# A transformer megakernel: the last four pairs of heads attended by chunks of queries, their projections in one stream, output projections inside the loop

## The chip, the cores and the metric

One Trainium2 chip, 8 cores. Every core runs the same program on its own sequence of the batch of 8. The metric is the device time of the slowest core in microseconds, median of several runs; all times of the trace are of the slowest core of one profiled execution.

## The reference, cut to what matters

Per core the input x has 2048 rows (tokens) of 1024 numbers.

```
q, k, v = x @ wq + wq_b, x @ wk + wk_b, x @ wv + wv_b      # 16 heads of 64
q, k    = rope(q), rope(k)
y       = softmax(q @ k.T / 8) @ v                          # all 2048 keys, per head
x       = layernorm(x + y @ wo + wo_b)
for l in range(2):                                          # windowed layer
    h = shift_token(x); q, k, v = split(h @ wqkv[l])        # 8 heads of 64
    q, k = xpos(l2norm(q) * qs), xpos(l2norm(k) * ks)
    x = x + local_attention(q, k, v, window=512) @ wo[l]
    h = layernorm(shift_token(x)); a, g = split(h @ w1[l] + b1[l])
    x = x + (a * gelu(g)) @ w2[l] + b2[l]
x = layernorm(x + previous x)
```

## The kernel before, in words

A planner (class Plan) writes out an order of steps; the programs of the five engines walk through the same list of steps, each issuing its part, with semaphores between them. The 16 heads of the global attention go as 8 pairs. Stages:

*Load.* Tiles of x are cast and transposed; V of the first four pairs, and Q and K of pair 0, are projected.

*The loop of global attention* (attention, L316; pairs, L338). A chunk is 512 queries of a pair, a unit one tile of 128 keys of a chunk: 8 x 4 x 16 = 512 units, one per step. In a step TensorE issues the scores of its unit (two matmuls of 64 rows, L1037 and L1038, into one of two score buffers), then the segments of projections that the planner put there, then the values of the unit two steps back (two matmuls, L1095, with a row of ones that gives the softmax sums). ScalarE takes one exponential of 128x1024 per unit (L1502), which frees the score buffer for the unit after next. The order of chunks is all four of pair 0, all of pair 1, and so on to pair 5, then (6,0) (6,1) (6,2) (7,0) (7,1) (7,2) (6,3) (7,3).

Beside pair p the planner places the projections of pair p+1 (PAIR_JOBS): for each of the four chunks of columns a K and a Q job of 8 matmuls each (L1140), and for each of these a square sum "s" of one matmul with ones (L1145). Pairs 0 to 2 also have four V jobs of 8 matmuls (L1130). Jobs go first in, first out; their number per step follows a share `want` (60 steps, 42 for pair 7), at most 3 matmuls per step. In PAIR_JOBS the square sum of a projection stands two jobs behind it, but that of Q's last chunk directly behind it. Jobs use two PSUM banks, 6 and 7, in turn; a job is only begun when its bank has been left 2 steps (K, Q) or 1 step before.

A K or Q job is followed by a chain: VectorE rotates it (L1426 times the cosines, L1427 the shuffled copy, L1429 times the sines), GpSimd adds the two (L873, into QT or KT, two buffers each, by parity of the pair) and squares the sum (L878, four buffers); TensorE's square sum waits for that (semaphore P_sq, L1144); VectorE takes its maximum (L1432). From the maxima of all 8 comes a guard for the exponent of the next pair: planner entries G1 (one step behind the last square sum) and G2 (three behind), small operations of VectorE (L1293 to L1303) and ScalarE (L1551, L1553). The first exponential of a pair waits for it, and the first scores of a pair wait for its Q and K.

When a chunk closes, VectorE copies both accumulators (banks 4 and 5) out (L1265) and takes reciprocals of the sums over the next steps (L1282 to L1287), and GpSimd normalises into OT, 6 and 8 steps behind (L914, L921). When a chunk of queries is complete for all eight pairs, closed() queues its 8 output projections "W" (four row tiles, two halves, 8 matmuls each, L1151), 8 steps behind. VectorE adds each to the input row (L1436), takes its statistics (L1438), layer norm follows (L1376, L1378), GpSimd casts the row (L863), and TensorE transposes it in the job "X" (eight transposes, L1166), evicted by VectorE (L1444, L1446). SyncE stores the row and loads the row four tiles on (L735 to L741), and GpSimd adds the output bias to it (L849, L857).

*Behind the loop* (layer, L372) the steps are "wide": up to a whole job per step, four banks, no scores. There the output projections that are left go between the k, q and v projections of window 0 of the windowed layer (L1175, L1179); then its units begin (L1046). GpSimd, on arriving there, first waits for the output projection of tile 11 (L832). The rest (windowed attention, the MLP, and the second layer) isn't touched but for two waits.

*Queues.* GpSimd's queue issues the weights: wqk of pair p+2 when pair p's successor is projected, at unit 3 of each pair (gpsimd_weights, L963), wo in pair 3, and in pair 4 the first windowed layer's QK and V weights (LQK, LV: they overlay V of the pairs that are done). SyncE's queue issues the input rows, the first table TAB[0] behind the values of pair 5 (L728), bias, rows and spills. GpSimd multiplies the scale into the table (gpsimd_fold, L989) at unit 12 of (7,0).

## Time and profile before

| | us |
|---|---|
| median of 3 runs | 2338.34 (2337.79 to 2338.49) |
| profiled execution: span of the slowest core (core 1) | 2338.8 |
| spans of the 8 cores | 2328.5 to 2338.8 |
| loop of global attention, first to last exponential | 109.2 to 778.4 |
| first unit of the windowed layer | 848.8 |

How to read it: the page gives busy time per engine over the whole span; the table of windows gives the same for stretches that one chooses, with the granted clock of TensorE (1.0 is 2.4 GHz, 0.5 is 1.2 GHz); the timeline lists instructions in order of time, with the idle time before one, and what ended it, in brackets; the chain of waits sums those by the instruction that waited and the one waited for. PE is TensorE, DVE is VectorE, ACT is ScalarE, POOL is GpSimd, SP is SyncE.

### The profile page before, as it was taken

What the parts mean: (1) busy time and instruction counts of PE and PEld (TensorE: products, weight loads), DVE (VectorE), ACT (ScalarE), POOL (GpSimd) and SP (SyncE); (2) the same over time, 40 slices, a digit from 0 to 9 for tenths busy, and PEclk for the clock granted to TensorE, in tenths of its full rate; (3) what the DMA queues carried; (4) which work ended last, traced back from release to release, by engine and by line L of the source; (5) the groups of instructions that cost most, each with busy time, mean ns of one, the idle gap of its engine ahead of it and who ended that gap; (6) DMA issues with size and microseconds to landing.
All of it is one profiled execution on the core that took longest, in us unless ns stands there. A gap on an engine that the chain in (4) does not pass through costs nothing.

```text
span 2338.8 us, 33607 instructions; the slowest of 8 cores (2328.5 to 2338.8 us)
## 1 busy us (share of the span) xinstructions
PE 2094.3 (90%) x10320; PEld 852.1 (36%) x10320; DVE 1159.5 (50%) x1791; ACT 1121.9 (48%) x1316; POOL 673.8 (29%) x558
## 2 busy tenths in 40 slices
PE   5899999999979878778899999997777889999998
PEld 2332222222223333333444444443333334444443
DVE  4555665556647767776422221115777642222455
ACT  1288888889876336666311111115666632111100
POOL 2232343333434564420110002217442011000353
PEclk9899999999989889998999999999999899999999
DMA  8200002300012250224472213423023447221343
GB/s 204 55 1 10 10 1 46 64 10 1 19 45 102 97 163 23 77 97 134 121 128 38 45 19 94 141 90 118 25 76 97 135 120 127 37 44 21 117 162 126
DMA packets 51641, 177.68 MB, mean 76 GB/s; under 512 B 6672, under 2 KB 7056, under 8 KB 49040
## 3 DMA queue, kind: packets, MB, share of 16 engines
q1 hardware_dynamic: 36352, 124.15, 15.5%
q0 software_dynamic: 15120, 51.39, 13.0%
q8 instruction: 93, 1.52, 0.3%
q14 instruction: 76, 0.62, 0.1%
HBM read 184.95 MB, written 41.95 MB: 97 GB/s over the span
## 4 chain that ended last, share of the span: by engine, by line
PE 72%; DVE 10%; issue 8%; ACT 4%; DMA 3%; POOL 2%; DVEq 0%; ACTq 0%; SPq 0%; POOLq 0%
PE PS L1218 24%; PE PS L1233 13%; PE PS L1095 9%; PE PS L1037 6%; PE PS L1140 5%; PE PS L1179 3%; PE PS L1130 2%; PE PS L1151 2%; PE PS L1175 2%; DMA ARENA<-x 2%; PE PS L1107 2%; ACT ARENA L1502 1%; PE PS L1185 1%; DVE ARENA L1407 1%; PE PS L1046 1%
## 5 line engine op out<-in xcount | busy, mean ns | idle before, releaser
L1502 ACT ACTIVATE ARENA<-PS,gbias 128x1024 bf16<-128x1024 f32 x512 | 552.4, 1115 | 97.7 <-PE PS L1038 93.7
L1218 PE MATMUL PS<-ARENA 128*128 128x512 bf16 x2688 | 588.9, 382 | 0.0
L1218 PEld LDWEIGHTS PS<-ARENA 128*128 128x128 bf16 x2688 | 264.5, 99 | 319.8 <-issue 8.9
L1326 DVE SCALAR_TENSOR_TENSOR ARENA<-PS,b_s,ARENA 128x512 bf16<-128x512 f32 x168 | 126.0, 750 | 432.8 <-ACT ARENA L1575 432.7
L1575 ACT ACTIVATE ARENA<-PS,b_s 128x512 f32<-128x512 f32 x168 | 115.5, 687 | 438.9 <-PE PS L1218 438.8
L1095 PE MATMUL PS<-ARENA 128*128 128x512 bf16 x1024 | 309.7, 390 | 8.8 <-ACT ARENA L1502 6.9
L1233 PE MATMUL PS<-ARENA 128*128 128x512 bf16 x1408 | 308.2, 380 | 4.4 <-DVE ARENA L1320 4.4
L1037 PE MATMUL PS<-ARENA 64*128 64x512 bf16 x512 | 201.7, 394 | 12.6 <-ACT ARENA L1502 11.1
L1038 PE MATMUL PS<-ARENA 64*128 64x512 bf16 x512 | 202.3, 395 | 0.0
L1233 PEld LDWEIGHTS PS<-ARENA 128*128 128x128 bf16 x1408 | 137.5, 98 | 168.9 <-issue 7.5
L931 POOL DMA_DIRECT2D ARENA<-l_w x36 | 19.0, 528 | 589.9 <-PE PS L1218 589.0
L1513 ACT ACTIVATE ARENA<-PS,lbias 128x1024 bf16<-128x1024 f32 x144 | 154.4, 1087 | 62.0 <-PE PS L1053 61.7
L873 POOL TENSOR_TENSOR ARENA<-ARENA 128x512 bf16<-128x512 f32 x64 | 82.1, 1284 | 339.7 <-DVE ARENA L1429 339.7
L1140 PE MATMUL PS<-ARENA 128*128 128x512 bf16 x512 | 159.0, 390 | 5.3 <-DVE ARENA L1415 4.2
L1179 PE MATMUL PS<-ARENA 128*128 128x512 bf16 x512 | 133.0, 392 | 28.3 <-DVE ARENA L1407 13.2
L1265 DVE COPY ARENA<-PS 128x1024 f32<-128x1024 f32 x64 | 78.3, 1223 | 158.9 <-PE PS L1095 111.9
L890 POOL TENSOR_TENSOR ARENA<-ARENA 128x512 f32<-128x512 f32 x64 | 85.3, 1332 | 225.6 <-DVE ARENA L1407 223.2
L1332 DVE TENSOR_TENSOR ARENA<-PS,ARENA 128x1024 f32<-128x1024 f32 x32 | 39.2, 1224 | 198.3 <-PE PS L1233 180.9
L1557 ACT ACTIVATE rstd<-mv,eps_s 128x1 f32<-128x1 f32 x64 | 18.8, 294 | 241.9 <-DVE mv L1369 241.8
L1037 PEld LDWEIGHTS PS<-ARENA 64*128 64x128 bf16 x512 | 47.5, 93 | 235.9 <-issue 235.8
L1095 PEld LDWEIGHTS PS<-ARENA 128*128 128x128 bf16 x1024 | 90.8, 98 | 116.9 <-issue 43.8
L1287 DVE RECIPROCAL ARENA<-ARENA 128x128 f32<-128x128 f32 x128 | 111.9, 918 | 2.2
(125 smaller groups left out, 2621.2 us busy)
## 6 DMA issues: line engine op xcount, KB each, us to landing
ARENA<-spill_x SPq DMA_DIRECT2D x80, 512.0 KB, 3.9
spill_x<-ARENA SPq DMA_DIRECT2D x64, 512.0 KB, 2.6
ARENA<-l_w POOLq DMA_DIRECT2D x44, 512.0 KB, 5.2
ARENA<-x SPq DMA_DIRECT2D x32, 512.0 KB, 5.3
ARENA<-l_w POOLq DMA_DIRECT2D x44, 256.0 KB, 8.6
ARENA<-xpos SPq DMA_DIRECT2D x8, 1024.0 KB, 7.0
ARENA<-spill_x SPq DMA_DIRECT2D x32, 256.0 KB, 3.1
out<-ARENA SPq DMA_DIRECT2D x16, 512.0 KB, 2.7
```

The lines of the kernel that those rows point to most:

```text
L1037: e.matmul(S[:, 0:512], kt[0:64, i * 128:(i + 1) * 128], q[0:64, :], start=True, stop=True)
L1038: e.matmul(S[:, 512:1024], kt[64:128, i * 128:(i + 1) * 128], q[64:128, :], start=True, stop=True).then_inc(s.T_qk, 1)
L1095: k = e.matmul(bank(4 + h), m.V[a][i][:, 64 * h:64 * h + 128], P[:, h * 512:(h + 1) * 512], start=first, stop=final)
L1140: k = e.matmul(out, m.WQK[a % 2][:, c * 256 + col:c * 256 + col + 128], m.XW[b][:, c, :], start=c == 0, stop=c == 7)
L1179: k = e.matmul(out, m.LQK[:, col:col + 128], m.XW[a][:, c, :], start=c == 0, stop=c == 7)
L1218: k = e.matmul(bank(2 * p + ag), m.W1[cc % 4][:, c * 256 + ag * 128:c * 256 + ag * 128 + 128], m.XW[b][:, c, :], start=c == 0, stop=c == 7)
L1233: k = e.matmul(bank(2 * (t % 3) + h), m.H2[t // 4][cc][:, (t % 4) * 128:(t % 4 + 1) * 128], m.W2[:, cc * D + h * 512:cc * D + (h + 1) * 51 ...
L1287: e.reciprocal(r, r).then_inc(s.V_rc, 1)
L1326: e.scalar_tensor_tensor(m.H2[b][cc], bank(2 * mlp_pair(i)[0]), b1c[:, cc:cc + 1], m.GL[i % 3], ALU.add, ALU.mult).then_inc(s.V_h2, 1)
L1502: e.activation(exps(u), bank(2 * (u % 2), 2), AF.Exp, bias=gbias[a % 2][:, b:b + 1], scale=GSCALE).then_inc(s.S_exp, 1)
L1513: e.activation(exps(u).rearrange("p (h t) -> p h t", h=2)[:, :, 0:width], bank(2 * (u % 2), 2).rearrange("p (h t) -> p h t", h=2)[:, :, 0: ...
L1575: e.activation(m.GL[i % 3], bank(2 * mlp_pair(i)[0] + 1), AF.Gelu, bias=b1c[:, NHC + cc:NHC + cc + 1]).then_inc(s.S_gel, 1)
```

## The change

Pairs 0 to 3 (SWEPT) are attended as before; pairs 4 to 7 then go by chunks of queries: (4,0) (5,0) (6,0) (7,0) (4,1) ... (7,3). The projections of pairs 1 to 7 and the 12 V jobs are pushed at once, 600 matmuls in all, each square sum directly behind its projection in the queue, V jobs between those of pairs 1 and 2. `want` gives 120 of them within 61 steps of each of the first two pairs, then 360 over 167 steps; afterwards a step may take 1 or 2 matmuls in turn. A new test, squared(), lets a square sum go at the earliest 4 steps behind its projection, and K of a pair only once its buffer is free. A square sum that may go is placed in the other bank, ahead of the projection that is open. Banks are taken by which was left first. Jobs are numbered anew by the order in which they end.

The pairs in flight need four buffers for Q and K: two lie where they were, two over V of the first pairs. So LQK is loaded in two halves, each when the buffers under it are done with, and TAB[0] by GpSimd's queue in (6,3); its fold is at unit 8 of (7,3), and a normalisation behind it waits for it. The weights of pairs 3 to 7 are issued when Q of the pair two before is done. The guards have a buffer per pair. The core of the diff:

```diff
@@ -160,8 +160,10 @@
 
 MM = {"V": 8, "K": 8, "Q": 8, "s": 1, "W": 8, "X": 8, "v": 8, "k": 8, "q": 8, "o": 4, "h": 8, "Y": 8}
 
-PAIR_JOBS = [("K", 0), ("K", 1), ("K", 2), ("s", 4), ("K", 3), ("s", 5), ("Q", 0), ("s", 6), ("Q", 1), ("s", 7),
-             ("Q", 2), ("s", 0), ("Q", 3), ("s", 1), ("s", 2), ("s", 3)]
+SWEPT = 4
+
+QK_BUF = (0, 1, 0, 1, 2, 0, 3, 1)
+
 LAYER_TILES = [[(4, 0, 0, 512)], [(5, 128, 0, 384), (7, 384, 384, 128)], [(6, 256, 0, 256), (1, 0, 256, 256)],
                [(3, 0, 0, 512)], [(2, 0, 0, 384), (0, 0, 384, 128)]]
 
@@ -191,14 +193,25 @@
         self.attention()
         self.layer(0)
         self.layer(1)
+        self.renumber()
         self.index = {j: g for g, j in enumerate(self.jobs)}
+
+    def renumber(self):
+
+        order = [g for st in self.steps for g in st.done]
+        at = {g: k for k, g in enumerate(order)}
+        self.jobs = [self.jobs[g] for g in order]
+        self.banks = [self.banks[g] for g in order]
+        for st in self.steps:
+            st.segs = [(at[g], m0, m1) for g, m0, m1 in st.segs]
+            st.done = [at[g] for g in st.done]
 
     def bank(self, job):
 
         if self.wide:
             self.turn = (self.turn + 1) % 4
             return 4 + self.turn
-        return 13 - max(6, self.banks[-1]) if self.banks else 6
+        return 6 if self.left.get(6, -2) <= self.left.get(7, -2) else 7
 
     def now(self):
         return len(self.steps)
@@ -211,9 +224,19 @@
         s = Step()
         now = self.now()
         s.tr, s.qk, s.mlp, s.w2, s.nk = tr, qk, mlp, w2, nk
+        if self.open is not None and qk is not None and not self.wide:
+            other = 13 - self.banks[self.open[0]]
+            i = next((i for i, (_, job) in enumerate(self.queue) if job[0] == "s" and self.squared(job)), None)
+            if i is not None and self.left.get(other, -2) + 1 <= now:
+                s.segs.append((len(self.jobs), 0, 1))
+                s.done.append(len(self.jobs))
+                self.jobs.append(self.queue.pop(i)[1])
+                self.banks.append(other)
+                self.left[other] = now + 1
+                mm -= 1
         while mm > 0:
             if self.open is None:
-                i = next((i for i, (ready, _) in enumerate(self.queue) if ready <= now), None)
+                i = next((i for i, (ready, job) in enumerate(self.queue) if ready <= now and self.squared(job)), None)
                 if i is None or (len(s.done) > 1 and not self.wide):
 
                     break
@@ -231,6 +254,7 @@
             mm -= 2 if self.jobs[g][0] in "hX" else m1 - m0
             if m1 == end:
                 s.done.append(g)
+                self.left[self.banks[g]] = now + (2 if self.jobs[g][0] in "KQ" else 1)
                 self.open = None
             else:
                 self.open[1] = m1
@@ -252,13 +276,21 @@
         self.steps.append(s)
         for g in s.done:
             self.ended[self.jobs[g]] = now
-            self.left[self.banks[g]] = now + (2 if self.jobs[g][0] in "KQ" else 1)
             self.follow(self.jobs[g], now)
         for u in s.av:
             if self.units[u][-1]:
                 self.closed(self.units[u][0], now)
         return s
 
+    def squared(self, job):
+
+        kind, l, a, b = job
+        if kind == "K" and a > 0:
+            return a in self.free
+        if kind != "s" or a == 0:
+            return True
+        return self.ended.get(("K", 0, a, b - 4) if b >= 4 else ("Q", 0, a, b), self.now()) + 4 <= self.now()
+
     def mm_left(self):
         return sum(2 if j[0] in "hX" else MM[j[0]] for _, j in self.queue) + (self.open[2] - self.open[1] if self.open else 0)
 
@@ -268,6 +300,7 @@
         if kind == "s" and b == 3:
             self.later[now + 1].append(("G1", 0, a))
             self.later[now + 3].append(("G2", 0, a))
+            self.ended[("G2", a)] = now + 3
         elif kind == "W" and b == 1:
             self.later[now + 1].append(("L1", 0, a))
             self.lns.append((now + 3, 0, a, "X"))
@@ -314,41 +347,36 @@
             self.step(8)
 
     def attention(self):
-        for p in range(NP - 2):
-            if p < 4:
-                for t in range(4 * p + 4, min(4 * p + 8, NT)):
-                    self.push("V", 0, t, 1)
-            for kind, c in PAIR_JOBS:
-                self.push(kind, 0, p + 1, c)
-            self.pairs([(p, j) for j in range(4)], 60, 3)
-
-        for kind, c in PAIR_JOBS:
-            self.push(kind, 0, NP - 1, c)
-        self.pairs([(6, 0), (6, 1), (6, 2)], 42, 3)
-        for p, j in ((7, 0), (7, 1), (7, 2), (6, 3), (7, 3)):
+
+        tiles = iter(range(4, NT))
+        for p in range(1, NP):
+            for c in range(8):
+                kind, c4 = ("K", c) if c < 4 else ("Q", c - 4)
+                self.push(kind, 0, p, c4)
+                self.push("s", 0, p, c4 + (4 if kind == "K" else 0))
+                if p < 3 and c >= 2:
+                    self.push("V", 0, next(tiles), 1)
+        order = [(p, j) for p in range(SWEPT) for j in range(4)] + [(p, j) for j in range(4) for p in range(SWEPT, NP)]
+        total, given, s = self.mm_left(), 0, 0
+        done = {2: (0, 3), 3: (1, 3), 4: (1, 3), 5: (2, 3), 6: (2, 3), 7: (3, 3)}
+        for p, j in order:
+            self.free = [a for a in range(NP) if a < 2 or done[a] in order[:order.index((p, j))]]
             n = len(self.chunks)
             self.chunks.append(("g", 0, p, j))
             for kt in range(NT):
                 u = len(self.units)
                 self.units.append((n, kt, kt == 0, kt == NT - 1))
-                self.step(3, qk=u)
+                if given < total:
+                    want = 120 * (s // 64) + -(-120 * min(s % 64 + 1, 61) // 61) if s < 128 else 240 + -(-360 * (s - 127) // 167)
+                    self.step(min(3, want - given), qk=u)
+                    given = total - self.mm_left()
+                else:
+                    self.step(1 + s % 2, qk=u)
+                s += 1
+            if (p, j) in ((0, 3), (1, 3), (2, 3), (3, 3), (4, 0), (5, 0), (6, 0)):
+                assert ("G2", p + 1) in self.ended, (p, j)
         while self.pend:
             self.step(8)
-
-    def pairs(self, chunks, steps, most):
-
-        total = self.mm_left()
...
-        m.QT = [at(115 + 8 * i, T, BF16) for i in range(2)]
-        m.KT = [at(119 + 8 * i, T, BF16) for i in range(2)]
+        m.QT = [at(k, T, BF16) for k in (115, 123, 35, 43)]
+        m.KT = [at(k, T, BF16) for k in (119, 127, 39, 47)]
         m.WV = [at(131 + 8 * i, NF * 512, BF16) for i in range(2)]
...
-            e.wait_ge(s.T_av, 384)
-            e.dma_start(out=m.TAB[0], in_=dins["xpos"][0]).then_inc(s.D_tab0, 16)
             job_done(e, "Q", 0, NP - 1, 3)
...
                             e.tensor_tensor(m.XR[t], m.XR[t], m.BO, ALU.add).then_inc(s.P_xr, xr.up())
-                    if kind == "g" and a == NP - 1 and b == 0 and i == 12:
+                    if kind == "g" and a == SWEPT + 1 and b == 3 and i == 1:
+
+                        e.wait_ge(s.T_qk, units_of[n])
+                        e.dma_start(out=m.LQK[:, 0:4 * D], in_=dins["l0_wqk"][:, 0:4 * D]).then_inc(s.D_lw, 16)
+                    if kind == "g" and a == NP - 2 and b == 3 and i == 3:
+
+                        e.wait_ge(s.T_av, valued[units_of[n]])
+                        e.dma_start(out=m.TAB[0], in_=dins["xpos"][0]).then_inc(s.D_tabp, 16)
+                    if kind == "g" and a == NP - 1 and b == 3 and i == 1:
+
+                        e.wait_ge(s.T_qk, units_of[n])
+                        e.dma_start(out=m.LQK[:, 4 * D:8 * D], in_=dins["l0_wqk"][:, 4 * D:8 * D]).then_inc(s.D_lw, 16)
+                    if kind == "g" and a == NP - 1 and b == 3 and i == 8:
                         gpsimd_fold(e, 0, 0)
+                        tabs = 2
                     if kind == "l" and b == 0 and i == 0 and a < NW - 1 and (l, a + 1) not in folded:
                         folded.append((l, a + 1))
                         gpsimd_fold(e, l, a + 1)
...
+                        if kind == "Q" and b == 3 and 0 < a < NP - 2:
+                            job_done(e, "Q", 0, a, 3)
+                            e.dma_start(out=m.WQK[a % 2], in_=dins["wqk"][a + 2]).then_inc(D_qk[a % 2], 16)
...
+                        if tabs:
+                            e.wait_ge(s.P_tab, tabs)
...
-            if p + 2 < NP:
+            if p == 0:
                 job_done(e, "Q", 0, p, 3)
                 e.dma_start(out=m.WQK[p % 2], in_=dins["wqk"][p + 2]).then_inc(D_qk[p % 2], 16)
             if p == 3:
@@ -970,7 +1018,6 @@
                 e.dma_start(out=m.WO, in_=dins["wo"]).then_inc(s.D_wo, 16)
             if p == 4:
                 e.wait_ge(s.T_av, 256)
-                e.dma_start(out=m.LQK, in_=dins["l0_wqk"]).then_inc(s.D_lw, 16)
                 e.dma_start(out=m.LV, in_=dins["l0_wv"]).then_inc(s.D_lw, 16)
 
...
```

Left out are renamed indices, the buffers of the guards, the semaphore D_tabp of the first table, the second while loop of attention and the wait for three pieces (48) of D_lw instead of two.

## Rows read from the trace of the kernel before

**Rows 1.** The page, part 1: busy time of each engine, its share, and its instructions.

```profile
PE 2094.3 (90%) x10320; PEld 852.1 (36%) x10320; DVE 1159.5 (50%) x1791; ACT 1121.9 (48%) x1316; POOL 673.8 (29%) x558
```

**Rows 2.** The table of windows over the stages: length, busy time (instructions) of each engine, clock, DMA.

```profile
109.20:191.80 82.60, 79.09 (x352) 23.24 (x353) 44.08 (x83) 69.71 (x67) 26.59 (x23) 0.96 0.03 5
...
592.10:662.70 70.60, 61.23 (x265) 17.41 (x264) 47.24 (x67) 52.43 (x52) 35.52 (x26) 0.92 0.15 53
...
701.40:778.40 77.00, 72.58 (x379) 26.21 (x378) 56.42 (x93) 55.69 (x64) 32.79 (x21) 1.00 0.31 106
778.40:848.80 70.40, 55.17 (x261) 24.68 (x259) 55.46 (x101) 13.12 (x26) 39.26 (x37) 0.83 0.25 89
```

**Rows 3.** The timeline of TensorE: start, length, line, operation, names, form; count of those merged.

```profile
502.11 0.39 PE L1037 MATMUL PS<-ARENA 64*128 64x512 bf16 x1
...
502.97 0.39 PE L1037 MATMUL PS<-ARENA 64*128 64x512 bf16 x1
...
775.17 0.39 PE L1037 MATMUL PS<-ARENA 64*128 64x512 bf16 x1
...
776.68 0.39 PE L1037 MATMUL PS<-ARENA 64*128 64x512 bf16 x1
...
778.31 0.61 PE L1166 MATMUL PS<-ident_s,ARENA 128*128 128x128 bf16 x8
```

**Rows 4.** The table of windows over single chunks of 16 units, columns as in rows 2.

```profile
212.00:232.10 20.10, 19.95 (x93) 6.10 (x92) 11.28 (x20) 17.55 (x16) 7.09 (x6) 1.00 0.00 1
252.00:274.30 22.30, 20.05 (x86) 5.56 (x85) 15.77 (x28) 17.31 (x18) 10.03 (x9) 0.92 0.11 17
...
412.20:435.10 22.90, 18.84 (x80) 5.04 (x79) 14.38 (x25) 17.48 (x19) 7.72 (x7) 0.93 0.14 24
...
662.70:680.20 17.50, 15.60 (x66) 3.83 (x64) 5.46 (x7) 16.32 (x17) 5.63 (x4) 0.95 0.00 1
```

**Rows 5.** The timeline at the end of pair 5: Q's last projection and its square sum.

```profile
578.94 0.39 PE L1140 MATMUL PS<-ARENA 128*128 128x512 bf16 x1
...
580.78 0.65 DVE L1426 SCALAR_TENSOR_TENSOR ARENA<-PS,bqk_s,ARENA 128x512 f32<-128x512 f32 x1
...
585.66 0.38 PE L1145 MATMUL PS<-ARENA,ones_s 128*128 128x512 bf16 x1 [2.96 <-POOL ARENA L878]
...
586.15 0.69 DVE L1432 TENSOR_REDUCE mx<-PS 128x1 f32<-128x512 f32 x1 [2.02 <-PE PS L1145]
```

**Rows 6.** The chain of waits: who waited for whom, total us, times, longest.

```profile
PE PS L1145 <- POOL ARENA L878: 18.3, 7, 3.0
```

**Rows 7.** The timeline behind the projection of K, chunk 0, of pair 1.

```profile
137.29 0.39 PE L1140 MATMUL PS<-ARENA 128*128 128x512 bf16 x1
...
137.85 0.75 DVE L1426 SCALAR_TENSOR_TENSOR ARENA<-PS,bqk_s,ARENA 128x512 f32<-128x512 f32 x1 [0.31 <-PE PS L1140]
...
140.27 1.25 POOL L873 TENSOR_TENSOR ARENA<-ARENA 128x512 bf16<-128x512 f32 x1 [42.94 <-DVE ARENA L1429]
...
141.66 1.04 POOL L878 TENSOR_TENSOR ARENA<-ARENA 128x512 bf16<-128x512 bf16 x1
...
142.24 0.39 PE L1140 MATMUL PS<-ARENA 128*128 128x512 bf16 x1
```

**Rows 8.** The timeline of TensorE behind the loop.

```profile
785.20 6.41 PE L1151 MATMUL PS<-ARENA 128*128 128x512 bf16 x16 [3.19 <-DVE ARENA L1265]
...
801.97 1.44 PE L1151 MATMUL PS<-ARENA 128*128 128x512 bf16 x3 [3.00 <-POOL ARENA L921]
```

**Rows 9.** Groups of instructions from 778.4 to 848.8: count, busy us, mean ns, idle before.

```profile
L1436 DVE TENSOR_TENSOR ARENA<-PS,ARENA 128x512 f32<-128x512 f32 x14 | 9.5, 676 | 9.8 <-PE PS L1151 9.8
...
L1378 DVE TENSOR_SCALAR ARENA<-ARENA,rstd,nmr 128x1024 f32<-128x1024 f32 x8 | 7.4, 924 | 0.9
...
L1444 DVE COPY ARENA<-PS 128x512 bf16<-128x512 bf16 x8 | 3.3, 416 | 2.1 <-PE PS L1166 2.0
```

**Rows 10.** The issue of the QK weights of the first windowed layer, from issue to landing.

```profile
DMA to landing us min/median/max: 18.5/18.5/18.5
```

29 lines of the change are left out of this document (11 added, 18 removed), and 2 rows, old and new, of the table PSB.

## Prediction

> **What bounds the kernel now.** The page comes first: TensorE is busy in 2094.3 of 2338.8 us [rows 1], so time can only come from work that leaves it or from its waits. The table of windows, cut at the ends of stages, then says where it waits. The loop of 512 units of global attention runs from 109.2 to 778.4 us, 669.2 us. While pair 0 is attended (64 units) it takes 82.6 us, 79.1 of them busy; pair 6's first three chunks take 70.6 with 61.2 busy; the 48 units with output projections 77.0 with 72.6 busy; and the 70.4 us between the last exponential and the first unit of the windowed layer have only 55.2 busy, at a granted clock of 0.83 (1.0 is 2.4 GHz, 0.5 is 1.2) [rows 2].
>
> The timeline prices a unit. With no projection matmul a unit of scores and values takes TensorE 0.86 us, with three 1.51, and eight transposes are 0.61 [rows 3]; that is 0.216 for a matmul. ScalarE's exponential holds a unit to about 1.07, and a chunk of 16 units without projections takes 17.5 us, 1.094 each [rows 4]. So with fewer than one matmul per unit ScalarE bounds, above it TensorE. The chunk at 212.0 with 28 matmuls took 20.1 where 16 x 0.86 + 28 x 0.216 = 19.8: 0.3 to 0.4 goes at each change of chunk. The last chunk of a pair is different: 22.3 us at 252.0 with 20 matmuls (18.1 by the same sum), 22.9 at 412.2 with 14 (about 17.3 by ScalarE) [rows 4]. The timeline shows why: the square sum of Q's last chunk comes right behind its projection and waits 2.96 us for GpSimd's square [rows 5]. The chain of waits has 18.3 us in 7 such waits [rows 6], and the exponentials, the guard of the next pair and the lower clock behind the stall add as much again. Summed over the pairs: 3 x 4.2 + 3 x 5.6 + 13 (pair 7, where 29.9 us went into one chunk) = 42 us.
>
> **The change, part by part.** *Square sums later.* The planner now lets a square sum go at the earliest 4 steps after its K or Q, and in this dense stream the next projection is open then, so it goes at exactly 4. The 42 us above go. But the chain has a price that is the same in every unhurried case. The last matmul of K's first chunk starts at 137.29; VectorE starts at 137.85, GpSimd's sum at 140.27, its square at 141.66 for 1.04, so the square is there at 142.70, 5.02 behind the matmul's end at 137.68. The place behind the scores four units later is 142.24, where the old order has another job [rows 7]. With the 0.15 us that a semaphore takes (VectorE started 0.17 behind the matmul's end), a square sum put there starts at 142.85: 0.61 us late, with TensorE, which works in order, standing still behind it. Steps of 0, 3 and 3 matmuls between give nearly the same distance (0.86 + 2 x 1.51 against 3 x 1.29 = 3.87 both), steps of 1, 0, 3 give 0.4 less, 3, 2, 2 give 0.2 more; I take 0.67 on average. On top comes what VectorE is late: where the square sum and the next projection's end fall into the same step, the maximum (0.69 [rows 5]) goes ahead of the rotation, 0.3 to 0.5 us; where a chunk's copy or reciprocals lie ahead, more (the projection of 578.94 was taken up at 580.78, 1.27 late [rows 5]). In the old order most were on time, at a lower rate. I take 0.3 on average, so 0.95 x 56 square sums = 53 us. Bounds: 0 (windows longer than I count), 1.5 x 56 = 84.
>
> *One stream, at another pace.* 600 matmuls (7 pairs x 72, 12 V tiles x 8) are given by unit 294: 120 per 64 units for two pairs, then 360 over 167. TensorE bounds both. 128 x (0.86 + 1.875 x 0.216) = 161.9 us. 166 x (0.86 + 2.169 x 0.216) = 220.5.
>
> *Output projections in the loop.* Chunks 0 to 3 of queries of pairs 4 to 7 close at units 320, 384, 448 and 512, so the 192 matmuls of three chunks and some 12 groups of eight transposes fit into the last 218 units at 1.5 per unit. Of these 144 carry them: 144 x (0.86 + 1.5 x 0.216) + 12 x 0.18 for the transposes, which the planner counts as two matmuls = 172.7. The other 74 stay with ScalarE: 74 x 1.094 = 81.0. Changes of chunk: 27 x 0.4 = 11, and 4.5 for waits beside output projections (the old 48 units with three at a time took 77.0 [rows 2] where 48 x 1.51 and the changes make 73.7; the pace is now half, over three times as many).
>
> Loop: 161.9 + 220.5 + 172.7 + 81.0 + 11 + 4.5 = 651.6; with 53 of new waits and 1 for the guards of pairs 1 and 2, whose last square sum still comes only 4 units before they are used, 705.6. Before 669.2: **36 us more.**
>
> *Behind the loop.* Before, 105 matmuls of output projection and 8 transposes are left after the last unit; after, 64 and about 4. VectorE is busy in 55.5 of those 70.4 us [rows 2] and is the late one: the copy of the last chunk held TensorE 3.19 us, after which 16 matmuls ran at 0.40 each, and GpSimd's normalisation, queued behind its wait for the output projection of tile 11, held it 3.00 more [rows 8]. Six evictions fewer are 6 x 0.68 and as much again for their statistics, four tiles of layer norm 4 x 0.92 and, by my estimate, 0.7 each of small operations, four transposed tiles 4 x 2 x 0.42 [rows 9]: 18 us of VectorE. The wait for tile 11 is fulfilled on arrival. So 70.4 becomes 55.5 - 18 = 37.5 of VectorE plus 9 of waits: 46.5, **24 us less**. Bounds: 12 (only TensorE's 41 matmuls and the 3.0) and 34.
>
> *Moved loads and adds.* The first table goes from SyncE's queue to GpSimd's, and the first layer's QK weights go in two halves, the second at unit 497. The whole took 18.5 us to land [rows 10]; half of it, 9 us, is there before unit 512, 17 us later: 0. The Trainium skill, page "SBUF — State Buffer", section "SBUF: two separate sides", speaks against it: descriptors of a DMA issued on GpSimd's queue are held up while VectorE has the port that they share. By that rule the half waits behind a few VectorE copies; no row of this trace shows it. The rows give 0, the rule up to a few us. What is queued behind these waits on GpSimd's queue is a square or a normalisation; the waits (units passed, pairs closed) are fulfilled when it reaches them. The table fold moves to unit 504, two operations of a GpSimd that was busy in 32.8 of the last 77.0 us [rows 2], and the four adds of input and bias come at unit 310, where no guard of a next pair is open: 0, and if GpSimd were late there, the normalisation of a chunk would be, for which nothing waits within 8 units.
>
> **Sum.** 2338.8 + 36 - 24 = 2350.8 by the profiled execution, which lies 0.5 above the median of the runs: 2350.
>
> **Rivals.** *A, the forecast:* the four-unit distance is too short, every projection pays; 2336 to 2368. For it: rows 7, which need no assumption about the load. Chance 0.50.
> *B, half of it:* the windows are longer or VectorE earlier than I think, 25 us of waits instead of 53: 2322 (2315 to 2336). For it: changes of chunk lengthen some windows. Chance 0.24.
> *C, faster, the waits are gone:* the distance of four units reaches the chain. It decides from 5.2 us between a projection's end and its square sum's place; then 651.6 + 1 in the loop and 24 behind it: 2338.8 - 16.6 - 24 = 2298. Against it: the longest distance that the unit prices allow at this pace is 4.9 us. Chance 0.14.
> *D, slower still:* in the dense stretch VectorE falls behind and each wait is 1.5 us, or the region behind the loop keeps its length for another reason (the second table's load waits for the last layer norm as before): 2370 to 2385. Chance 0.09.
> *E, the second half of the weights is late*, by the port's rule: the first K of the layer waits some 5 us, 2355. Chance 0.03; the change otherwise does what it says, since the planner fixes the order.
>
> **How the numbers follow.** A change within 0.2% (4.7 us) can't be told from none. A holds 2336 to 2343 with a fifth of its chance. Faster: C 0.14, most of B 0.19 = 0.33. Same: 0.10 of A, 0.05 of B = 0.15. Slower: 0.40 + 0.09 + 0.03 = 0.52. The range leaves out the ends of C and D: 2304 to 2370; A alone would be 2336 to 2368. The predicted time is A's.
>
> **What would show it.** Right: square sums waiting for GpSimd's square in some 50 places, of 0.3 to 1.5 us each, where before 7 waited; no exponential late by 4 us at a new pair; loop end near 815 (before 778.4); the first unit of the windowed layer some 46 us behind it; chunks between units 128 and 294 of 25 us. Wrong: square sums that start without a wait (then C), or a region behind the loop that is still 65 us or longer (then D), or TensorE waiting for VectorE's evictions ahead of projections rather than at square sums.

## The result, and the profile after

The changed kernel takes **2419.58 us** (2419.18 to 2419.79), against 2338.41 beside it on the same chip: 1.0327 times the time of before, 95% interval 1.0294 to 1.0360. It is slower, as forecast, by 81 us where 12 were forecast; the range ended at 2370. By the ratio it is 76 us. Some executions of a version run slower, with the cores of a die at a lower granted clock; the ratios leave them out, the medians below may hold some, so where the two differ the ratio counts.

The page of the changed kernel (its line numbers are those of the changed file: scores L1084 and L1085, values L1142, V jobs L1177, K and Q L1187, square sums L1192, output projections L1198, exponential L1549, the guard's VectorE part L1340 to L1347 and ScalarE part L1598):

```profile
span 2417.6 us, 33608 instructions; the slowest of 8 cores (2400.1 to 2417.6 us)
PE 2100.7 (87%) x10320; PEld 851.6 (35%) x10320; DVE 1169.4 (48%) x1791; ACT 1123.5 (46%) x1316; POOL 674.7 (28%) x560
```

TensorE is busy for 6 us more than before [rows 1]; the other 72 us are waits. The table of windows, first the whole loop, then four stretches: the first pair, units 192 to 256 in the dense stream, the last 64 units, and the region behind the loop.

```profile
core 4: us, PE busy (x) PEld busy (x) DVE busy (x) ACT busy (x) POOL busy (x), PEclk, DMA share, GB/s
112.60:858.30 745.70, 643.47 (x2926) 194.49 (x2926) 423.12 (x699) 560.78 (x550) 265.74 (x214) 0.96 0.13 33
```
```profile
112.60:201.60 89.00, 79.70 (x367) 24.74 (x368) 45.23 (x91) 70.46 (x67) 26.48 (x23) 1.00 0.04 7
396.20:511.60 115.40, 91.73 (x395) 27.94 (x394) 74.67 (x116) 70.72 (x69) 48.64 (x43) 0.93 0.17 28
776.40:858.30 81.90, 73.40 (x351) 21.97 (x350) 41.89 (x65) 69.78 (x73) 27.89 (x21) 0.98 0.33 91
858.30:904.30 46.00, 36.00 (x170) 15.58 (x170) 35.25 (x62) 11.65 (x21) 22.39 (x28) 0.96 0.06 24
```

The loop grew from 669.2 to 745.7 us, +76.5 where the forecast had +36. The stretch behind it shrank from 70.4 to 46.0, as forecast (46.5). In the dense stretch TensorE is idle in 24 of 115 us. The chain of waits, TensorE's rows in the loop (us in total, times, longest):

```profile
PE PS L1084 <- ACT ARENA L1549: 49.4, 22, 6.0
PE PS L1192 <- POOL ARENA L921: 30.3, 40, 1.9
PE PS L1187 <- DVE mx L1479: 12.7, 8, 2.4
```

Row 2 is the wait of the forecast: square sums for GpSimd's square, 40 of them, 0.76 us each. It is not the largest. Row 1 is: TensorE can't write the next scores because the exponential before them has not run, 22 times and up to 6.0 us. Most of it lies in two stretches. The first, from 293 to 594 us, holds the guards of pairs 3 to 7; the second, from there to the end of the loop, has no guard but nine waits of ScalarE at layer norms. TensorE's waits in each:

```profile
PE PS L1084 <- ACT ARENA L1549: 23.2, 5, 6.0
```
```profile
PE PS L1084 <- ACT ARENA L1549: 19.2, 13, 4.1
```

Row 3 of the table above is a K or Q whose bank still holds a square sum that VectorE has not reduced.

The timeline shows what holds the exponential. These are units 198 and 199: the first rows are the rotation of a K chunk, then a reciprocal of the chunk that has just closed, then the guard of pair 4.

```profile
408.89 0.65 DVE L1473 SCALAR_TENSOR_TENSOR ARENA<-PS,bqk_s,ARENA 128x512 f32<-128x512 f32 x1
...
410.29 0.75 DVE L1476 SCALAR_TENSOR_TENSOR ARENA<-ARENA,bqk_s 128x512 f32<-128x512 f32 x1
...
410.96 0.95 DVE L1334 RECIPROCAL ARENA<-ARENA 128x128 f32<-128x128 f32 x1
...
411.82 0.10 DVE L1340 TENSOR_REDUCE mk_s<-mx 128x1 f32<-128x4 f32 x1
...
413.77 1.11 DVE L1347 TENSOR_TENSOR gc<-gprod,gsw 128x4 f32<-128x4 f32 x1
414.98 0.30 ACT L1598 ACTIVATE gc<-gc,tiny_s 128x4 f32<-128x4 f32 x1 [5.67 <-DVE gc L1347]
415.37 0.20 ACT L1600 ACTIVATE gc<-gc 128x4 f32<-128x4 f32 x1
415.51 1.12 ACT L1549 ACTIVATE ARENA<-PS,gbias 128x1024 bf16<-128x1024 f32 x1
```

ScalarE's part of the guard stands in its queue one step behind the last square sum. It waits 5.67 us there for VectorE, and the exponentials of the pair that is being attended, which have nothing to do with this guard, stand behind it. The scores of the unit after next need the buffer that such an exponential frees, so TensorE stops too. Pair 4's own first unit is 57 units away. The chain of waits has this in 7 places beside pair 0's (25.0 us, ahead of the loop), and the same form of wait at the layer norms inside the loop:

```profile
ACT gc L1598 <- DVE gc L1347: 53.4, 8, 25.0
...
ACT rstd L1604 <- DVE mv L1416: 17.2, 9, 3.8
```

That is 28.4 us beside pair 0's, and 17.2, of ScalarE's waits, which come back in the 49.4 of TensorE. Neither is new in kind. The loop of the kernel before has one wait of 4.5 us for a guard (pair 7's; 21.8 are again pair 0's, ahead of the loop), and 9.0 us in 5 places at layer norms:

```profile
ACT gc L1551 <- DVE gc L1300: 26.3, 2, 21.8
```

Behind the loop, the first unit of the windowed layer comes at 904.3 (before 848.8), but twelve units of the layer, from its first exponential to its thirteenth, take 68.3 us instead of 53.4. The timeline of GpSimd and SyncE:

```profile
908.12 1.04 POOL L906 CAST ARENA<-ARENA 128x1024 bf16<-128x1024 f32 x1 [0.74 <-DVE ARENA L1425]
916.31 3.10 POOL L1042 TENSOR_SCALAR ARENA<-ARENA,sc 128x512 f32<-128x512 f32 x2 [7.15 <-DMA ARENA<-xpos]
```
```profile
908.48 1.15 SPq L785 DMA_DIRECT2D ARENA<-xpos  x2
```

SyncE issues tables 1 and 2 behind the last layer norm, now 4 us after the first unit where it was 0.5 before it; GpSimd waits 7.15 us to fold them, and TensorE stands still for 10.9 us (its longest wait in this stretch was 5.3 before, at another job).

**Where the 75 us are.** Means over the 8 cores, each stretch between the same instructions of both kernels:

| stretch | before | after | difference |
|---|---|---|---|
| start to first exponential | 107.0 | 111.6 | +4.6 |
| loop | 669.0 | 744.0 | +75.0 |
| last exponential to the first of the layer | 70.1 | 47.4 | -22.7 |
| first 12 units of the layer | 53.3 | 67.1 | +13.8 |
| on to the MLP | 195.4 | 198.6 | +3.2 |
| rest | 1239.5 | 1240.2 | +0.7 |

Of the rest, 3.0 more in the second layer's attention stand against 2.7 less ahead of it.

### The profile page after: what moved, and what is told of

It reads as the page before. It is cut to its first block, busy times and chain, and to the rows that moved or that the text cites. A ratio compares the mean times of both kernels' runs of the same rounds, so it can differ in the third digit from the quotient of the medians.

```text
span 2417.6 us, 33608 instructions; the slowest of 8 cores (2400.1 to 2417.6 us)
## 1 busy us (share of the span) xinstructions
PE 2100.7 (87%) x10320; PEld 851.6 (35%) x10320; DVE 1169.4 (48%) x1791; ACT 1123.5 (46%) x1316; POOL 674.7 (28%) x560
## 3 DMA queue, kind: packets, MB, share of 16 engines
q0 software_dynamic: 15408, 52.44, 12.7%
## 4 chain that ended last, share of the span: by engine, by line
PE 63%; DVE 16%; issue 9%; POOL 5%; ACT 4%; DMA 3%; DVEq 1%; POOLq 0%; ACTq 0%; SPq 0%
PE PS L1265 23%; PE PS L1280 13%; PE PS L1142 5%; PE PS L1084 4%; PE PS L1187 3%; PE PS L1198 2%; PE PS L1226 2%; PE PS L1222 2%; POOL ARENA L916 2%; DVE ARENA L1474 2%; PE PS L1177 2%; PE PS L1232 2%; POOL ARENA L921 1%; DVE ARENA L1473 1%; PE PS L1154 1%
## 5 line engine op out<-in xcount | busy, mean ns | idle before, releaser
L1549 ACT ACTIVATE ARENA<-PS,gbias 128x1024 bf16<-128x1024 f32 x512 | 552.5, 1116 | 139.2 <-PE PS L1085 135.9
L1142 PE MATMUL PS<-ARENA 128*128 128x512 bf16 x1024 | 309.8, 390 | 4.3 <-issue 1.1
L1084 PE MATMUL PS<-ARENA 64*128 64x512 bf16 x512 | 202.2, 396 | 51.8 <-ACT ARENA L1549 49.4
L1085 PE MATMUL PS<-ARENA 64*128 64x512 bf16 x512 | 203.2, 397 | 0.0
L1187 PE MATMUL PS<-ARENA 128*128 128x512 bf16 x512 | 151.4, 396 | 17.6 <-DVE mx L1479 12.7
L1084 PEld LDWEIGHTS PS<-ARENA 64*128 64x128 bf16 x512 | 47.4, 93 | 276.2 <-issue 276.2
L1142 PEld LDWEIGHTS PS<-ARENA 128*128 128x128 bf16 x1024 | 90.8, 99 | 122.3 <-issue 46.2
```

What stands on the lines that cost most here:

```text
L1084: e.matmul(S[:, 0:512], kt[0:64, i * 128:(i + 1) * 128], q[0:64, :], start=True, stop=True)
L1085: e.matmul(S[:, 512:1024], kt[64:128, i * 128:(i + 1) * 128], q[64:128, :], start=True, stop=True).then_inc(s.T_qk, 1)
L1142: k = e.matmul(bank(4 + h), m.V[a][i][:, 64 * h:64 * h + 128], P[:, h * 512:(h + 1) * 512], start=first, stop=final)
L1187: k = e.matmul(out, m.WQK[a % 2][:, c * 256 + col:c * 256 + col + 128], m.XW[b][:, c, :], start=c == 0, stop=c == 7)
L1549: e.activation(exps(u), bank(2 * (u % 2), 2), AF.Exp, bias=gbias[a][:, b:b + 1], scale=GSCALE).then_inc(s.S_exp, 1)
```

## The experiments

A few runs change several things at once; each says which. Times are compared with the kernel before on the same chip.

**1. Square sums two units later.** Only the distance changes.

```diff
-        return self.ended.get(...) + 4 <= self.now()
+        return self.ended.get(...) + 6 <= self.now()
```

> The changed kernel with one number altered: a square sum may go 6 steps behind its projection instead of 4. The places of all projections shift a little, since the two banks now free in turn (no step without a matmul between units 128 and 290). Theory 1 (too short a distance): the 37 us in which TensorE waits at square sums for GpSimd's square go, and most of the 14 us in which the next projection waits for VectorE's maximum: 40 to 50 us faster than the changed kernel, near 2375. Theory 2 (VectorE is simply overloaded in the dense stretch, so the wait comes back at another place): under 15 us faster. Theory 3 (the guard in ScalarE's queue is the main cost): the stalls of 4 to 6 us at the guards stay as they are.

Measured: 2369.0, ratio 1.0130 (1.0110 to 1.0150): 46 us less by the ratios, 50 by the medians. The loop went from 745.7 to 700.3. The plan then has the square sums 6 to 8 units behind, most of them 7. Its rows:

```profile
PE PS L1084 <- ACT ARENA L1549: 42.1, 21, 6.0
PE PS L1187 <- DVE mx L1479: 6.6, 8, 1.7
PE PS L1192 <- POOL ARENA L921: 1.5, 1, 1.5
```

So the distance of four units cost 46 to 50 us, but not all of it at the square sums: their waits fell by 28.8 (30.3 to 1.5), those of K and Q by 6.1, those for exponentials by 7.3; the rest isn't settled. The guards' stalls of up to 6.0 us stayed.

**2. ScalarE's part of the guard later,** by four units for pairs 3 to 6 and two for pair 7; VectorE's part ahead of it stays where it is, and its last operation, which needs ScalarE's result, follows one unit behind. Of the edit, for these pairs:

```diff
             self.later[now + 1].append(("G1", 0, a))
-            self.later[now + 3].append(("G2", 0, a))
+            self.later[now + late - 1].append(("GA", 0, a))
+            self.later[now + late].append(("G2", 0, a))
...
-                    if what == "G1":
+                    if what == "GA":
                         e.wait_ge(s.V_g, 6 * b + 5)
```

> The changed kernel with ScalarE's part of the guard (two small operations) 4 steps later for pairs 3 to 6 and 2 later for pair 7, and VectorE's last operation one step behind it; nothing else moves. Theory 3 (ScalarE stands in order behind the guard's wait, and the exponentials and TensorE with it): five stalls of 3 to 6 us go, 20 to 25 us faster than the changed kernel, near 2397. Theory 2 (VectorE overloaded): TensorE then waits at square sums and banks instead, under 8 us faster.

Measured: 2397.2, ratio 1.0248 (1.0223 to 1.0273), loop 726.1: 18 us less by the ratios, 22 by the medians, for two small activations moved in a queue. This is the wait that the forecast did not have. TensorE's rows:

```profile
PE PS L1194 <- POOL ARENA L923: 37.1, 46, 1.9
PE PS L1086 <- ACT ARENA L1551: 29.5, 17, 4.3
```

The waits for exponentials fell by 19.9 (from 49.4), and 6.8 of that came back at the square sums (from 30.3).

**3. Both.**

> Both edits together. Theories 1 and 3 add: 60 to 75 us faster than the changed kernel, 2345 to 2360, that is about where the forecast had the changed kernel with no wait at all in the loop plus what the windowed layer loses behind it. Theory 2: under 25 us faster.

Measured: 2354.0, ratio 1.0069 (1.0050 to 1.0089), loop 677.4. By the ratios the two together give 60 us, where the sum of each alone is 65 (66 and 73 by the medians). TensorE's waits in this loop, against the rows above:

```profile
PE PS L1086 <- ACT ARENA L1551: 24.9, 18, 3.9
PE PS L1189 <- DVE mx L1481: 7.0, 9, 1.7
```
```profile
PE PS L1194 <- POOL ARENA L923: 1.5, 1, 1.5
```

Of 40 waits for GpSimd's square one is left.

**4. The change's planner in the order of before.** One stream with square sums at 6 units and late guards, but chunks as in the kernel before, and a gentler pace: 390 matmuls by unit 244, the rest by 420 (1.60, then 1.19 per unit), V jobs spread over four pairs. Output projections come at 3 per unit again, and the output weights are loaded a pair later.

```diff
+        order = [(p, j) for p in range(6) for j in range(4)] + [(6, 0), (6, 1), (6, 2), (7, 0), (7, 1), (7, 2), (6, 3), (7, 3)]
+        pace = [(0, 0), (244, 390), (420, 600)]
```

> The change without its order of chunks: the chunks go as before the change, one stream of projections at 1.60 matmuls per unit up to unit 244 and 1.19 from there to 420, square sums 6 steps behind, guards late for every pair, the load of the output weights at (4,0). If the stalls at the ends of pairs (42 us in the old trace) go and nothing comes for them, 35 to 45 us faster than the kernel before, 2293 to 2303. If one stream at an even pace is no better than the old one, 2330 to 2345.

Measured: 2346.0, ratio 1.0043 (1.0022 to 1.0063): 43 us above the first expectation, and next to the second (an even pace is no better). The loop took 660.9. The rows of its waits name a part of what was missed:

```profile
PE PS L1195 <- DVE mx L1487: 15.6, 10, 2.6
```
```profile
PE PS L1206 <- DVE ARENA L1501: 6.3, 4, 2.4
```

Ten projections began in a bank whose square sum had just been placed, and output projections in a bank that VectorE was still evicting. The new bank() picks the bank that was left first; where both were left at the same step it takes bank 6, even if the last job went there. The plan of the changed kernel has two successive jobs in one bank 6 times in the load stage, 52 times in the loop and 15 times in the layers; the plan of before never has.

**5. The tie of banks alone,** on the changed kernel.

```diff
-        return 6 if self.left.get(6, -2) <= self.left.get(7, -2) else 7
+        a, b = self.left.get(6, -2), self.left.get(7, -2)
+        return 6 if a < b or (a == b and self.banks and self.banks[-1] == 7) else 7
```

> The changed kernel; only where both job banks were left at the same step, the one not used by the last job is taken. Theory: the 8 starts of K or Q that waited 14.5 us in all for VectorE's maximum of a square sum just placed in the same bank go: 2419.6 less 10 to 15, about 2407. Rival: VectorE is behind as a whole, and what waited at the start of a projection waits at the next square sum instead: 2416 to 2420.

Measured: 2398.8, ratio 1.0251 (1.0236 to 1.0266), 18 us less by the ratios. The size was somewhat above the theory's and the place was another. In the loop the waits of K and Q for the maximum fell only from 12.7 to 5.9. By the means over the cores the loop gave 3.6, the start 4.0, the first 12 units of the layer 2.7, and the attention stages behind them 3.8 and 4.0. The plan then has no pair of jobs in one bank outside the loop, and still 44 in it, where the square sum is put in the other bank by a rule of its own. So nearly all of the 4.6 us at the start and the 6 us in the attention of the two layers, which no step of the forecast touches, are this one line.

**6. Tables 1 and 2 ahead of the last layer norm,** on the changed kernel.

```diff
+                if t == NT - 1:
+                    job_done(e, "W", 0, 15, 1)
+                    e.wait_ge(s.P_xr, 16)
+                    for w in (1, 2):
+                        e.dma_start(out=m.TAB[w], in_=dins["xpos"][w]).then_inc(D_tab[w], 16)
                 e.wait_ge(s.V_ln, ln_index(0, t) + 1)
```

> The changed kernel; SyncE issues the two loads of tables 1 and 2 ahead of its wait for the layer norm of tile 15, as soon as their buffers are free (output projection of tile 15 and GpSimd's last add). Theory: the 10.9 us gap of TensorE behind the first unit of the windowed layer comes from these loads; it shrinks to the 5.3 us of before or less: 2419.6 less 5 to 11, about 2412. Rival: the folds on GpSimd are late for their own sake (its queue, not the loads), no change: 2419.

Measured: 2417.3, ratio 1.0333 (1.0318 to 1.0348): no difference that can be told from the 1.0327 of the changed kernel. In the profile GpSimd's wait went from 7.15 to 3.7 us and TensorE's gap from 10.9 to 7.5, and the first 12 units from 67.1 to 63.9 (means); the loads were issued at 907.0, still only 0.9 ahead of the first unit, since they overlay buffers that the last output projection uses. The loads are a part of the 13.8 us, a small one.

**7. On the kernel before: the last square sum of each pair alone** 5 units behind its projection; the pace is 55 and 39 units instead of 60 and 42, so that the last one still ends within its pair. The test in the planner:

```diff
+        if kind != "s" or a == 0 or b != 3:
+            return True
+        return self.ended.get(("Q", 0, a, b), self.now()) + 5 <= self.now()
```

> The kernel before with one edit: the square sum of Q's last chunk of each pair is placed at least 5 units behind its projection (the pace is 55 and 39 units instead of 60 and 42, so that it still ends in its pair). Theory (as in the prediction): this square sum alone costs 42 us in 7 places, so the time is 2338.4 less 35 to 42, 2297 to 2303, with no wait of the square sum for GpSimd above 1 us and the last chunk of a pair near 18 us. Rival: VectorE and the guard are what is late at a pair's end, and the wait only moves to the first exponential of the next pair: 2325 to 2338.

Measured: 2353.1, ratio 1.0056 (1.0039 to 1.0072): slower by 13 us, and the theory, a term of the forecast, falls; the denser pace is in this too. TensorE's waits in its loop:

```profile
PE PS L1044 <- ACT ARENA L1509: 29.4, 16, 6.0
PE PS L1102 <- ACT ARENA L1509: 9.6, 15, 1.1
PE PS L1147 <- DVE ARENA L1434: 7.0, 7, 1.7
PE PS L1152 <- POOL ARENA L885: 6.0, 7, 1.4
PE PS L1152 <- DVE ARENA L1434: 3.6, 3, 1.2
```

The 18.3 us at the square sums [rows 6] became 6.0 and 3.6 more for VectorE's rotation. In their place the exponentials wait for the guard; the kernel before had this row instead of the first:

```profile
PE PS L1037 <- ACT ARENA L1502: 11.1, 8, 3.9
```

ScalarE's waits for the guard in this loop are 16.4 us in 7 places (38.3 less pair 0's 21.9), against one of 4.5 before. The row, and the timeline at one of them:

```profile
ACT gc L1558 <- DVE gc L1307: 38.3, 8, 21.9
```
```profile
438.73 0.30 ACT L1558 ACTIVATE gc<-gc,tiny_s 128x4 f32<-128x4 f32 x1 [2.52 <-DVE gc L1307]
```

So in the kernel before, it seems, the stall at the square sum gave VectorE time to catch up before the guard. Without it the guard is exposed, here too in front of another pair's exponentials (pair 4's guard at unit 249, seven units before pair 4).

**8. The same, with ScalarE's part of the guard 2 units later.**

> The kernel before with the last square sum 5 units behind its projection as in the last such run, which was slower (2353.1), and ScalarE's part of the guard 2 units later. Theory: the stall at the square sum had covered the guard; with the sum moved, the exponentials waited for the guard instead (31.9 us of excess in 16 places, against 12.5). So with the guard later as well most of that goes: 2353 less 15 to 25, 2328 to 2338. Rival: the denser end of each pair (three matmuls a unit) costs it, and the guard is not it: 2348 to 2353.

Measured: 2334.1, ratio 0.9980 (0.9967 to 0.9992), 18 us less than run 7. That decides against the denser pace as the main cost of run 7. The row of waits for the exponential fell from 29.4 to 15.9 us. The loop takes 663.7 by the means (669.0 before). So of the "42 us" that the forecast put down to the last square sums, moving them gives 5, with the guard moved too and the pace that this needed.

**9. Run 4 with the tie broken, the tables first, and ScalarE's part of a layer norm two units later in the loop.**

```diff
             self.later[now + 1].append(("L1", 0, a))
-            self.lns.append((now + 3, 0, a, "X"))
+            self.later[now + (3 if a < 12 else 1)].append(("LA", 0, a))
+            self.lns.append((now + (5 if a < 12 else 3), 0, a, "X"))
```

> The one-stream planner in the chunk order of before (square sums at 6 units, guards late), which took 2346.0, now with the tie of banks broken as in d1, tables 1 and 2 loaded ahead of the last layer norm, and ScalarE's part of a layer norm inside the loop two units later. Theory: the 18 us of K and Q starts that waited for VectorE's maximum and some 8 us at output projections go: 2312 to 2325, the loop at about 635. Rival: VectorE's backlog is the cause and the bank only where it shows: 2335 to 2346.

Measured: **2309.0, ratio 0.9864 (0.9848 to 0.9881)**: faster than both kernels, by more than was expected. Three things differ from run 4 at once; of these the tie and the tables were also run alone (5 and 6), the layer norms weren't. The windows of its loop and the stretch behind it:

```profile
core 2: us, PE busy (x) PEld busy (x) DVE busy (x) ACT busy (x) POOL busy (x), PEclk, DMA share, GB/s
108.20:751.00 642.80, 603.94 (x2789) 186.55 (x2846) 398.28 (x664) 558.53 (x543) 251.06 (x205) 1.00 0.13 32
751.00:817.50 66.50, 51.80 (x252) 22.89 (x256) 55.06 (x98) 13.70 (x29) 39.92 (x38) 0.90 0.29 99
```

With few stalls left the granted clock of the loop is 1.00 (0.97 before, 0.96 in the changed kernel). By record a matmul takes 216.5 ns (603.94 / 2789) where it took 219.8 before (625.58 / 2846; some records are missing here).

**10. The change's own order and pace with all five repairs** (square sums, guards, tie, tables, layer norms).

> The changed kernel with its order of chunks, its pace and its stream as they are, and five repairs together: square sums at 6 units, ScalarE's part of the guards later, the tie of banks broken, tables 1 and 2 loaded ahead, ScalarE's part of a layer norm inside the loop two units later. The first two alone gave 2354.0. The tie gave 18 on the changed kernel, the tables 2, the layer norms wait about 15 in the loop: 2354 less 25 to 35, 2319 to 2329, which is 9 to 19 below the kernel before. If the dense stream (2.2 matmuls per unit over 167 units) has a cost of its own, 2335 or more.

Measured: 2320.1, ratio 0.9924 (0.9901 to 0.9946). By the ratios the five repairs give back 94 us, more than the 76 that the change cost (99 and 81 by the medians).

**11 and 12. Milder forms of the order,** with the repairs: six or five pairs swept, so that the last projections are due later and the stream is thinner.

```diff
-SWEPT = 4
+SWEPT = 6
+        pace = [(0, 0), (244, 390), (386, 600)]
```

> As the version in the old order that took 2309.0, with pairs 0 to 5 swept and only pairs 6 and 7 by chunks of queries, and with the pace eased so that projections end by unit 386 and output projections come 2 or 3 to a unit. Theory: three chunks of output projections inside the loop take 19 to 23 us from behind it, as the change did, and put some 10 of them into the loop, which ScalarE bounds elsewhere: 2295 to 2304. Rival: the denser loop brings back waits of the same size: 2309.

> The same with pairs 0 to 4 swept and pairs 5, 6 and 7 by chunks of queries (needs the projections of pair 7 by unit 340, so a denser stream, and leaves the output projections at 1.75 a unit). Theory: same matmuls as with six pairs swept, some more excess in the denser stretch: 2297 to 2308. Rival: the density is the cost, 2315 or more.

Measured: 2340.6, ratio 1.0001 (0.9986 to 1.0016), and 2339.5, ratio 1.0012 (1.0001 to 1.0024): both missed. Against run 9, by the means: the loop is 669.8 and 676.2 instead of 643.1, the stretch behind it 59.2 and 55.1 instead of 66.1, the first 12 units of the layer 62.3 and 60.9 instead of 52.3. So the gain behind the loop is 7 and 11 us, not 19 to 23, and the first 12 units take as much back. In the loop, with six pairs swept, GpSimd's timeline shows one reason at 672 to 686 us, where TensorE's output projection waits 8.5 us for a normalisation (L981):

```profile
671.79 1.16 POOL L918 CAST ARENA<-ARENA 128x1024 bf16<-128x1024 f32 x1 [1.61 <-DVE ARENA L1437]
679.66 2.34 POOL L912 TENSOR_TENSOR ARENA<-ARENA 128x1024 f32<-128x1024 f32 x1 [6.71 <-DMA ARENA<-x]
681.95 1.26 POOL L972 TENSOR_TENSOR ARENA<-ARENA 64x512 bf16<-64x512 f32 x1
683.16 1.03 POOL L918 CAST ARENA<-ARENA 128x1024 bf16<-128x1024 f32 x1
684.34 1.26 POOL L981 TENSOR_TENSOR ARENA<-ARENA 64x512 bf16<-64x512 f32 x1
```

GpSimd stands 6.71 us for an input row to be loaded; the normalisation that the next output projections need is queued behind it. A second such stall, 8.2 us, follows at the next chunk of queries; together they are 16.7 of the 27 us.

**13, 14 and 15. The addition to that row 3 units later,** in runs 11, 12 and 10.

```diff
-                            added.setdefault(now + (6 if t < 7 else 3), []).append(t + 4)
+                            added.setdefault(now + (6 if t < 12 else 3), []).append(t + 4)
```

> Six pairs swept, as the run that took 2340.6, with GpSimd's addition of the output bias to the next input row placed 6 units behind the cast of the row before it also for tiles 7 to 11 (it was 3). Theory: there the two stalls of TensorE of 8.5 and 8.2 us come from GpSimd, which stands waiting for the row to be loaded with the normalisation of a chunk queued behind that wait; with the addition later they go: 2340.6 less 14 to 20, 2321 to 2327. Rival: the row's load is as late again and GpSimd still stands there: 2336 to 2341.

> Five pairs swept, as the run that took 2339.5, with the same edit. Same theory: its stalls at chunk ends of 5.9 and 8.2 us and the one of 3.5 us at a transpose go: 2322 to 2330. Rival: 2336 to 2340.

> The changed kernel with five repairs, which took 2320.1, and the same edit. There only 5 us of TensorE's waits come from that wait, at one transpose: 2320.1 less 3 to 6, about 2316. Together with the two others it shows whether the order of the change, once its waits are gone, is worth anything against the order of before with the same repairs (2309.0): if all three stay above 2312, it is not.

Measured: 2334.7, ratio 0.9989 (0.9969 to 1.0010); 2334.7, ratio 0.9973 (0.9962 to 0.9984); ratio 0.9915 (0.9892 to 0.9939), which is no difference to run 10. By the ratios run 13 gained 3 us on run 11, less than the intervals, where 14 to 20 were expected, and run 14 gained 9 on run 12, where 10 to 18 were. In run 13 the first of the two stalls is still 8.1 us, on core 5, whose timeline this is:

```profile
673.92 1.16 POOL L918 CAST ARENA<-ARENA 128x1024 bf16<-128x1024 f32 x1 [2.44 <-DVE ARENA L1437]
680.87 2.34 POOL L912 TENSOR_TENSOR ARENA<-ARENA 128x1024 f32<-128x1024 f32 x1 [5.80 <-DMA ARENA<-x]
```

The addition there is for tile 7, which already stood 6 units behind; the edit moved only those of tiles 11 and on, and the second stall went from 8.2 to 6.7. The row's round trip is what is late (on this core the store is issued at 673.79, the load at 677.02, and the addition starts at 680.87), and putting the normalisations ahead of it in GpSimd's queue wasn't tried. All three runs stay above run 9.

**What the order is worth** can be read from runs 10 and 9, both repaired (means of the cores): the stretch behind the loop is 48.0 against 66.1, 18.1 less, and the loop 663.1 against 643.1, 20.0 more, with 7.9 more in the first 12 units of the layer. What the order takes out of the region behind the loop comes back in the loop, and more in the first units of the layer. Why those take longer isn't shown; less work left to fill their gaps is a guess. The two runs differ in the pace of the stream too, which the order forces, so the two can't be parted here.

## Why the prediction was wrong in size

*The sign and the first mechanism were right, its size in part by luck.* Square sums four units behind their projection come too early: 40 wait where some 50 were forecast. But the term was 53 us of waits at square sums, and these rows hold 30.3; the 25 us of rival B were nearer. Run 1's 46 to 50 us come close to 53 only because it also took away 6 us at K and Q and 7 at the exponentials, which the term did not hold. The region behind the loop took 46.0 us (forecast 46.5). The weights' second half, rival E, was not late: no wait for it stands in TensorE's rows behind the loop. None of the five rivals held the measured time.

*The step that failed is the guard's price.* The text gives "1 for the guards of pairs 1 and 2", and "no exponential late by 4 us at a new pair". At the start of a pair that is nearly so (one wait of 2.0 us). But the guard was priced only by who needs its result, not by where its instructions stand. ScalarE's part waits inside the queue of exponentials, one step behind the last square sum, and in one stream VectorE is then busy with the next pair's K. TensorE's waits for exponentials are 49.4 us in all; 23.2 of them, in 5 places, lie at the guards of pairs 3 to 7, and run 2 gives 18 to 22 us for these. Another 19.2, in 13 places, lie where the output projections run, beside 17.2 us of ScalarE's waits at layer norms (9.0 in the kernel before). The prediction named the layer norm's VectorE time behind the loop and never its ScalarE part inside it. That part was moved only together with other repairs, so its own price isn't shown. The trace that the prediction read already had one such wait: 4.5 us at the guard of pair 7, within the chunk of 29.9 us whose excess of 13 it booked to a square sum.

*The tie in bank()* was read as a mere change of rule and priced at nothing. By run 5 it cost 18 us: 3.6 in the loop, where it made about half of the 12.7 us of waits at K and Q, and 14 in stages that the diff doesn't seem to touch.

*The gain at the end of a pair* was over-counted. The forecast took 42 us of excess and called it the square sums'. Run 7, which removes their distance of three units at a slightly denser pace, is slower, and run 8, with the guard moved, gives 5. How the rest divides between guard, pace and bank isn't shown; with all of it changed (run 9) the loop is 26 us shorter than before. The forecast's loop without waits, 651.6, wasn't reached in the order of the change (663.1 in run 10).

*The first units of the layer* were not priced. Rival D had the table's load "as before", but looked for it ahead of the first unit; it came behind it. Of the 13.8 us run 6 explains 3.2 and run 5 another 2.7; the rest is not settled. With all repairs (run 10) 60.1 us are left against 53.3.

By place, not by cause, the miss of the profiled executions is: loop 745.7 - 705.6 = 40.1, first 12 units 14.9, later stages 8.4, start 3.4, behind the loop 0.4 less, together 66.4 (2417.6 against the forecast's 2338.8 + 36.4 - 24 = 2351.2).

## What to carry to other kernels

Price a small operation by what stands behind it in its engine's queue, not by who needs its result: a guard that was due 57 units later stopped TensorE for 4.9 us because it stood among another pair's exponentials one step after its input. When a long wait is to be removed, list what it was giving time to; here the next waits in line were as long in sum. A tie in an allocator's rule is part of the change, in every stage that calls it. And work moved from a gap into a loop that its own engine bounds has to be priced in both places: with the repairs the gap was 18 us shorter and the loop 20 longer. Once the waits were mended, the kernel's old order with the new stream was the best version, 1.4% faster than before.

## What the runs showed of the hardware that was not expected

**A tiny VectorE operation can last as long as the GpSimd operation beside it.** The guard of pair 7 in the changed kernel, VectorE first, then GpSimd (the kernel before has the same at its guard of pair 7, a copy of 2.31 us):

```profile
583.24 0.17 DVE L1344 COPY gsw<-gprod 64x4 f32<-64x4 f32 x1
583.44 2.30 DVE L1345 COPY gsw<-gprod 64x4 f32<-64x4 f32 x1
585.85 2.19 DVE L1347 TENSOR_TENSOR gc<-gprod,gsw 128x4 f32<-128x4 f32 x1
```
```profile
583.38 4.63 POOL L879 TENSOR_TENSOR ARENA<-ARENA 128x1024 f32<-128x1024 f32 x2 [0.27 <-POOL ARENA L969]
```

The same copy of 64x4 takes 0.17 us, and 2.30 when it comes 0.06 us after GpSimd has begun an addition of 2.3 us: it ends when that ends, and so does the maximum beside the second addition. In the guards of pairs 4 to 6 it took 0.89, up to the end of a square. So the guard's chain of five operations, 1.2 us where GpSimd is idle (pair 0), took 6.3 here, and TensorE's longest wait in the loop (6.0 us) is at this guard. The Trainium skill, page "SBUF — State Buffer", section "SBUF: two separate sides", calls the port pair that the two engines share an exclusive lock: of a GpSimd operation and a VectorE operation that takes the pair, whichever starts first holds it for the whole instruction. These rows agree: the copy of 2.30 us and the maximum of 2.19 end within 0.1 us of the two additions. The forecast had used this rule for the descriptors of a DMA, where nothing was late, and not for the guard.

**The granted clock comes back with fewer stalls.** The loop of the changed kernel had a mean of 0.96; with the five repairs, for the same matmuls (2926 and 2927 records), TensorE's busy time was 628.5 us instead of 643.5, at a granted 0.99. So 15 of the some 80 us that the repairs give in the loop are TensorE's busy time at a higher mean clock, and not fewer idle microseconds.
